# Attention results in a ring of six, transposed back by the batch, and row maxima transposed by VectorE

**Profile.** One profiled execution on the slowest core, in us unless ns is written; L12 is line 12 of the kernel. 1 busy time (PEld: TensorE's weight loads), 2 busy tenths in 40 slices (PEclk: granted clock), 3 DMA queues, 4 the chain that ended last, 5 costly groups with the idle time before them and its releaser, 6 DMA issues.

```text
span 323.4 us, 5887 instructions
## 1 busy us (share of the span) xinstructions
PE 248.2 (77%) x1999; PEld 164.0 (51%) x2000; DVE 187.7 (58%) x422; ACT 131.5 (41%) x218; POOL 72.4 (22%) x124
## 2 busy tenths in 40 slices
PE   4885788877787774366888537489999999999990
PEld 3454555545554442124677532135666656666570
DVE  3868777676696646652587759023544455454541
ACT  4451757476566774124567410033223223333220
POOL 8300000000050502540233358300222011222222
PEclk9999999999999997775899956599999999999997
DMA  6999162422252660728500002240000000000000
GB/s 213 329 295 292 27 253 65 134 65 67 64 150 84 163 197 1 212 82 261 211 3 0 1 13 93 63 126 21 16 18 2 1 12 16 16 16 16 9 11 3
DMA packets 17415, 29.29 MB, mean 91 GB/s; under 512 B 2092, under 2 KB 12910, under 8 KB 17392
## 3 DMA queue, kind: packets, MB, share of 16 engines
q1 hardware_dynamic: 15952, 25.81, 26.9%
q0 software_dynamic: 1440, 3.17, 2.7%
HBM read 19.69 MB, written 10.03 MB: 92 GB/s over the span
## 4 chain that ended last, share of the span: by engine, by line
PE 55%; DVE 16%; issue 10%; DMA 6%; POOL 5%; ACT 5%; SPq 2%; POOLq 0%; ACTq 0%; DVEq 0%
PE ps L1098 35%; PE ps L1412 3%; DVE arena L842 3%; PE ps L1219 2%; PE ps L1169 2%; POOL sorted L447 2%; DMA arena<-Wf 2%; ACT wf_hi L476 2%; PE ps L1104 2%; DMA arena<-arena 2%; POOL sorted L420 2%; DVE wf_lo L682 1%; SPq L333 1%; PE ps L1165 1%; DMA ring<-wqkvT 1%
## 5 line engine op out<-in xcount | busy, mean ns | idle before, releaser
L1098 PE MATMUL ps<-wf_hi,arena 128*128 x336 | 81.9, 329 | 2.6 <-DVE arena L1026 1.6
L1098 PE MATMUL ps<-wf_lo,arena 128*128 x168 | 55.2, 328 | 0.0
L1098 PEld LDWEIGHTS ps<-wf_hi,arena 128*128 128x128 f16 x336 | 32.8, 98 | 26.6 <-issue 6.5
L635 ACT ACTIVATE arena<-ps 128x512 f32<-128x512 f32 x22 | 13.2, 598 | 64.9 <-PE ps L1098 64.9
L1026 DVE SCALAR_TENSOR_TENSOR arena<-ps,arena 128x512 f32<-128x512 f32 x22 | 15.2, 692 | 24.4 <-ACT arena L635 13.5
L1104 PE MATMUL ps<-wf_hi,ones 128*128 128x512 f16 x51 | 19.0, 549 | 11.9 <-issue 6.8
L412 POOL TENSOR_SCALAR veps<-mv 128x2 f32<-128x2 f32 x4 | 2.6, 640 | 103.4 <-DVE mv L890 103.4
L682 DVE SCALAR_TENSOR_TENSOR wf_lo<-ring,wf_hi 128x1024 f16<-128x1024 f32 x17 | 20.4, 1218 | 7.2 <-ACT wf_hi L476 7.2
L1098 PE MATMUL ps<-xT_hi,arena 128*128 x88 | 20.3, 296 | 5.3 <-DVE arena L986 4.6
L1098 PEld LDWEIGHTS ps<-wf_lo,arena 128*128 128x128 f16 x168 | 16.4, 98 | 9.4
L1219 PE MATMUL ps<-arena 128*32 128x256 f32 (+1 forms) x256 | 13.7, 331 | 8.9 <-DVE arena L862 5.5
(11 more groups left out here) (203 smaller groups left out, 525.2 us busy)
## 6 DMA issues: line engine op xcount, KB each, us to landing
ring<-Wf SPq DMA_DIRECT2D x17, 512.0 KB, 4.0
sorted<-fill SPq DMA_DIRECT2D x1, 4515.0 KB, 22.7
arena<-Wf SPq DMA_DIRECT2D x7, 512.0 KB, 7.4
arena<-sorted SPq DMA_DIRECT2D x22, 129.0 KB, 2.1
sorted<-fill SPq DMA_DIRECT2D x1, 1419.0 KB, 7.6
ring<-xT SPq DMA_DIRECT2D x4, 256.0 KB, 5.2
X<-x_tok SPq DMA_DIRECT2D x1, 1024.0 KB, 7.8
ring<-ctxT SPq DMA_DIRECT2D x2, 512.0 KB, 3.8
```

The lines of the kernel that those rows point to most:

```text
L635: a.activation(sg[:, half * 512:(half + 1) * 512], ps[:, 2 * half, :], ACT.Silu, scale=1 / W_SCALE).then_inc(sg3, 1)
L1098: last = t.matmul(dst, xs(k), ws(k), start=(k == 0 and m == 0), stop=(k == nk - 1 and m == 2))
```

**Old kernel.**

- median of 3 runs: 329.6 us (328.85 to 330.39)
- profiled execution, its own time: 325.26 us
- its span: 323.4 us
- TensorE busy: 248.2 us, 77%
- VectorE busy: 187.7 us, 58%
- ScalarE busy: 131.5 us, 41%
- 88 to 96 us, inside the attention: TensorE 6.92, VectorE 7.65, ScalarE 5.46 of 8 us
- 104 to 112 us, likewise: TensorE 5.49, VectorE 5.63, ScalarE 4.49 of 8 us

**Computes.**

```python
def _L0_attn_ref(in_features, q_proj, k_proj, v_proj, o_proj):
    ...
    Q, K, V = (proj(q_proj), proj(k_proj), proj(v_proj))
    scores = jnp.einsum('bhqd,bhkd->bhqk', Q, K) / math.sqrt(d_k)
    causal = jnp.triu(jnp.ones((S, S), dtype=bool), k=1)
    scores = jnp.where(causal, -jnp.inf, scores)
    attn = jax.nn.softmax(scores, axis=-1)
    out = jnp.einsum('bhqk,bhkd->bhqd', attn, V)
    out = out.transpose(0, 2, 1, 3).reshape(B, S, D)
    return out @ o_proj.T
```

**Change tried.** Six buffers OS instead of one. ScalarE copies each step's result into the next of them, and in the second step of the following batch TensorE transposes back four steps' results for one tile of 128 queries, and later in the same step for the other tile; VectorE normalises 16 heads at once. The value products wait for the copy of the step before and no longer for its normalisation. The last batch's back transposes come after the loop and use two banks. The maxima of a batch are transposed in blocks of 32x32 by one VectorE instruction, a step earlier, and four DMAs put them in one row of QT for all heads; TensorE has no part in it. GpSimd clears that row of the odd heads in QT[0] before the buffer's second use.

```diff
-        OS = carve([S], F32)
+        OS = [carve([S], F32) for _ in range(RINGO)]
...
+        def back_bank(b, qt):
+            return (4, 5)[qt] if b == B - 1 else 7
...
             def max_rows(b):
                 sp.wait_ge(mT_done, b + 1)
-                for par in range(2):
-                    row = par * SLOT + 3 * DK
-                    sp.dma_start(QT[b % 3][row:row + 1, par::2, :],
-                                 mT[par * PAIRS:(par + 1) * PAIRS, :]).then_inc(m_row, 16)
+                if b == 0:
+                    sp.wait_ge(const_z, 1)
+                    sp.wait_ge(const_q2, 2)
+                row = 3 * DK
+                rows = QT[b % 3][row:row + 1, :, :].rearrange("o h (t k r) -> o k (h t) r", t=TB, r=32)
+                for k in range(4):
+                    sp.dma_start(rows[:, k], mT[b % 2][32 * k:32 * (k + 1), :]).then_inc(m_row, 16)
...
+            pool.wait_ge(st_rdy, 2 * NG)
+            g.memset(QT[0][DK * 2:SLOT, 1::2, :].bitcast(F32), 0.0).then_inc(row_z, 1)
...
             def o_copy(n):
                 act.wait_ge(av_rdy, n + 1)
-                if n >= 1:
-                    act.wait_ge(oS_rdy, n)
-                a.activation(OS, ps[:, 6, 0:S], ACT.Copy).then_inc(o_sb, 1)
+                if n >= RINGO:
+                    act.wait_ge(oS_rdy, TB * ((n - RINGO) // NG + 1))
+                a.activation(OS[n % RINGO], ps[:, 6, 0:S], ACT.Copy).then_inc(o_sb, 1)
...
             def max_T(b):
-                dve.wait_ge(mT_rdy, b + 1)
-                if b >= 1:
-                    dve.wait_ge(m_row, 32 * b)
-                v.tensor_copy(mT[0:2 * PAIRS, :], ps16(bank_mT(b), slice(0, 2 * PAIRS))[:, 0:S]).then_inc(mT_done, 1)
...
+                dve.wait_ge(maxed, 2 * NG * (b + 1))
+                if b >= 2:
+                    dve.wait_ge(m_row, 64 * (b - 1))
+                v.transpose(mT[b % 2], Mn[b % 2]).then_inc(mT_done, 1)
+
+            def outputs(b, qt):
+
+                o = ps[:, back_bank(b, qt), :].rearrange("p (h c) -> p h c", c=HEAD)
+                dve.wait_ge(oS_rdy, TB * b + qt + 1)
+                link(v.reciprocal(Or[:, qt, :], o[:, :, DK]))
+                if qt == 0 and b >= 1:
                     dve.wait_ge(oT_rdy, b)
...
+                v.tensor_tensor(On[:, qt, :].rearrange("p (h c) -> p h c", c=DK), o[:, :, 0:DK],
+                                Or[:, qt, :].unsqueeze(2).to_broadcast([P, H, DK]), ALU.mult).then_inc(o_norm, 1)
...
             for step in range(STEPS):
                 b, g = divmod(step, NG)
-                if step >= 2:
-                    outputs(step - 2)
+                if b >= 1 and g == 1:
+                    outputs(b - 1, 0)
+                    outputs(b - 1, 1)
                 if step + AHEAD < STEPS:
                     maxima(*divmod(step + AHEAD, NG))
-                if g == 3 and b + 1 < B:
+                if g == 2 and b + 1 < B:
                     max_T(b + 1)
...
             def values(n):
...
-                if g == 2 and b + 1 < B:
-                    pe.wait_ge(mT_done, b + 2)
                 if n >= 1:
-                    pe.wait_ge(o_norm, n)
+                    pe.wait_ge(o_sb, n)
...
+            def out_S(b, qt):
+
+                pe.wait_ge(o_sb, NG * (b + 1))
+                if back_bank(b, qt) == 7:
+                    if qt == 1:
+                        pe.wait_ge(o_norm, TB * b + 1)
...
+                for g in range(NG):
+                    last = t.transpose(ps[:, back_bank(b, qt), g * P:(g + 1) * P],
+                                       OS[(NG * b + g) % RINGO][:, qt * P:(qt + 1) * P], identF[:, :])
                 last.then_inc(oS_rdy, 1)
...
                 if step != 1:
                     scores_T(b, g)
-                if step >= 2:
-                    out_S(step - 2)
+                if b >= 1 and g == 1:
+                    out_S(b - 1, 0)
...
                 if b >= 1 and g == 1:
-                    out_T(b - 1)
-                if g == 3 and b + 1 < B:
-                    max_rows(b + 1)
+                    out_S(b - 1, 1)
                 if step >= 1:
                     values(step - 1)
+                if b >= 1 and g == 1:
+                    out_T(b - 1)
...
-            out_S(STEPS - 2)
             values(STEPS - 1)
-            out_S(STEPS - 1)
+            out_S(B - 1, 0)
+            out_S(B - 1, 1)
             out_T(B - 1)
             out_project(B - 1)
```

More of the change, by code:

```diff
@@ L32 @@
 HEAD = 32
+RINGO = 6
 VW = DK + 1
@@ L152, in build @@
         Pf = [carve([3, G * P], F32) for _ in range(2)]
-        OS = carve([S], F32)
+        OS = [carve([S], F32) for _ in range(RINGO)]
         On = carve([TB, D], F32)
-        Or = carve([TB * G], F32)
+        Or = carve([TB, H], F32)
         OT_hi = carve([TB, NK, P], F16)
         OT_lo = carve([TB, NK, P], F16)
-        Mn = [carve([TB, 2, PAIRS], F16) for _ in range(2)]
-        mT = carve([S], F16)
+        Mn = [carve([TB * H], F16) for _ in range(2)]
+        mT = [carve([TB * H], F16) for _ in range(2)]
         at[0] = 0
@@ L189, in build @@
         in_late = [sem(f"in_late{r}") for r in range(LATE)]
-        const_z, const_r, const_s, const_m, const_q2, fillrow = (sem(n) for n in (
-            "const_z", "const_r", "const_s", "const_m", "const_q2", "fillrow"))
+        const_z, const_r, const_s, const_m, const_q2, row_z, fillrow = (sem(n) for n in (
+            "const_z", "const_r", "const_s", "const_m", "const_q2", "row_z", "fillrow"))
         filled = sem("filled")
@@ L195, in build @@
         kT_rdy, qT_rdy, kT_done, q_even, q_odd = (sem(n) for n in ("kT_rdy", "qT_rdy", "kT_done", "q_even", "q_odd"))
-        s_rdy, maxed, mT_rdy, mT_done, m_row = (sem(n) for n in (
-            "s_rdy", "maxed", "mT_rdy", "mT_done", "m_row"))
+        s_rdy, maxed, mT_done, m_row = (sem(n) for n in (
+            "s_rdy", "maxed", "mT_done", "m_row"))
         st_rdy, exped, av_rdy, o_sb, oS_rdy, o_norm = (sem(n) for n in (
@@ L226, in build @@
         bank_kT, bank_qT = bank_qk, bank_v
+        def back_bank(b, qt):
+            return (4, 5)[qt] if b == B - 1 else 7
         def v_heads(tt):
             return Vs[:, tt, 0:H * VW].rearrange("p (h c) -> p h c", h=H)
-        def bank_mT(b):
-            return 7 if b == 0 else 6
         def stacked_at(step):
@@ L836, in maxima @@
                 n = NG * b + g
-                dst = Mn[b % 2][:, :, :, 2 * g:2 * g + 2].rearrange("p t r a -> p t a r")
+                dst = Mn[b % 2].rearrange("p (h t) -> p t h", t=TB)[:, :, G * g:G * (g + 1)]
+                if g == 0 and b >= 2:
+                    dve.wait_ge(mT_done, b - 1)
                 dve.wait_ge(s_rdy, 2 * n + 1)
-                v.tensor_reduce(dst[:, 0], ps[:, 0, :].rearrange("p (a r k) -> p a r k", a=2, r=2),
+                v.tensor_reduce(dst[:, 0], ps[:, 0, :].rearrange("p (a k) -> p a k", a=G),
                                 AX.X, ALU.max, negate=True).then_inc(maxed, 1)
@@ L842, in maxima @@
                 v.tensor_reduce(dst[:, 1],
-                                ps[:, 1:3, :].rearrange("p c (a r k) -> p (a r) c k", a=2, r=2),
+                                ps[:, 1:3, :].rearrange("p c (a k) -> p a c k", a=G),
                                 AX.XY, ALU.max, negate=True).then_inc(maxed, 1)
             def max_T(b):
-                dve.wait_ge(mT_rdy, b + 1)
-                if b >= 1:
-                    dve.wait_ge(m_row, 32 * b)
-                v.tensor_copy(mT[0:2 * PAIRS, :], ps16(bank_mT(b), slice(0, 2 * PAIRS))[:, 0:S]).then_inc(mT_done, 1)
[L852 to L859, removed]
+                dve.wait_ge(maxed, 2 * NG * (b + 1))
[7 more added lines that the diff above has]
+                if qt == 0 and b >= 1:
                     dve.wait_ge(oT_rdy, b)
-                dst = On[:, :, g * G * DK:(g + 1) * G * DK].rearrange("p q (a c) -> p q a c", c=DK)
-                v.tensor_tensor(dst, o[:, :, :, 0:DK], inv_sum.unsqueeze(3).to_broadcast([P, TB, G, DK]),
-                                ALU.mult).then_inc(o_norm, 1)
+                v.tensor_tensor(On[:, qt, :].rearrange("p (h c) -> p h c", c=DK), o[:, :, 0:DK],
+                                Or[:, qt, :].unsqueeze(2).to_broadcast([P, H, DK]), ALU.mult).then_inc(o_norm, 1)
             def o_lo(b):
@@ L944, in _ @@
                     proj_lo(projected_at(step))
-            outputs(STEPS - 2)
-            outputs(STEPS - 1)
+            outputs(B - 1, 0)
+            outputs(B - 1, 1)
             stats1(B - 2)
@@ L1115, in qkv @@
                       lambda k: wqkv_lo[:, k, 0:2 * D], NK).then_inc(proj_qk, 1)
-                if tt == 2 * TB:
-                    pe.wait_ge(mT_done, 1)
-                elif tt == NT - 1:
+                if tt == NT - 1:
                     pe.wait_ge(oT_lo, 1)
@@ L1157, in scores @@
                     pe.wait_ge(q_odd, TB * (b + 1))
+                    if b >= 3:
+                        pe.wait_ge(row_z, 1)
                 if n >= 1:
@@ L1173, in scores @@
```

(14 more changed lines are left out.)

**Outcome.** Change in run time: -1.5%.

The changed kernel takes 322.0 us (320.68 to 323.14) where the kernel before takes 329.23 us in the same comparison: ratio 0.9847, interval 0.9802 to 0.9893. Measured a second time it took 322.1 against 327.43 us, ratio 0.9843 (0.9768 to 0.9917). Some executions of a kernel fall in a slower state, and the ratios compare the fast ones alone, so a ratio need not be the quotient of the two medians beside it. By the ratios the change is faster by about 1.5%, 5 us, and not by the 7.2 us between the first two medians. Executions of one kernel spread over some 3 us and more, and the two profiled ones lie closer to each other than the medians: spans of 323.4 and 320.8 us.

The account below looks back on a forecast made before the run. The prediction took the loop as bound by TensorE, VectorE and ScalarE waiting for each other in fixed orders, with no engine full. It summed 329.6 - 6.7 + 2.5 = 325.4 us, range 321.0 to 330.0 us.

Parts of the forecast that it names:

- The gain in the loop: Loop of 16 steps, about 36 to 123 us: 6.7 us expected back of 11.2 us of TensorE idle time.
- four visible waits of TensorE: In the loop: before value products 5.5 us, back transposes 3.5, maxima's transposes 1.0, row's DMA 1.2; all removed or given slack.
- six tenths: Share of the loop's 11.2 us idle time expected back, 6.7 us, as VectorE and ScalarE are nearly as loaded as TensorE.
- The freed value products: In the loop, value products need only the copy of the step before; TensorE's 5.5 us wait for VectorE's normalisation goes.
- the two bursts of four transposes: Second step of a batch: VectorE must wait for them; loss counted within the idle time not expected back.
- the four tenths: Loop idle time not expected back: turns into waits for VectorE and ScalarE or is lost in a batch's second step.
- the case for the other side: VectorE's and ScalarE's orders set the steps, removed waits return, bursts cost about 1 us per batch: 332.1 us; slower, chance 0.14.
- The row at the start: Before batch 0: four DMAs about 3.1 us against 1.56 for two, less some 0.4 for the TensorE trip: 1.2 us added.
- The end: After the loop: 2 transposes and one pair become 8 transposes and two pairs, partly overlapped: 1.3 us added.
- everything behind the attention only shifts with its end: After the attention: the rest moves with the attention's end, so the terms add straight to the kernel's time.

**Why the prediction was right, and where its sum was not.**

**The outcome.** Forecast were 325.4 us, a range of 321 to 330, and faster with 0.72; measured were 322.0 us against 329.2 (ratio 0.985), again 322.1 against 327.4. Direction and range held. The main cause is that the row of maxima leaves a step earlier and without TensorE: with that part alone put into the kernel before, it took 323.9 us against 327.8 (ratio 0.989); with the other part alone, the six result buffers with the back transposes by the batch, there was no gain (ratio 1.003); and with VectorE's transpose of the maxima moved one step later in the changed kernel it took 331.3 against 322.1, 1% slower than the kernel before.

**The gain in the loop was sized at 6.7 us and came to 7.2, but from other places.** The forecast added up four visible waits of TensorE, 11.2 us: for the normalisation 5.5, for ScalarE's copy 3.5, for the row's DMA 1.2 and before the maxima's transposes 1.0. It took six tenths of them. Read from the second of the loop's 16 steps to the last value product, the three steps that end a batch (its boundaries) gained 7.3 us, the second steps of the batches lost 6.1, and all the rest gained 6.0. So the sum came near by terms that cancelled, which is luck. The step that failed is the boundary: it was priced by the 1.2 us that TensorE waited for the DMA and the 1.0 us before the maxima's transposes. Left out was the value products' wait for VectorE's copy of the maxima, 1.51, 1.50 and 0.42 us at the three boundaries, since both used one PSUM bank. The profile lists it as "issue", with no engine named, and the kernel's text shows the semaphore; the first of the three lies before 60 us, where the window that was read begins. The waits did not all go, either: at the last boundary TensorE waits 2.2 us for the row, where it had waited 1.2, and the back transposes still wait 2.3 us for ScalarE's copy in place of 3.5, since the last of a batch's four copies comes just before them (in the first batch at 67.89 us, and the transposes start at 68.33).

**The freed value products.** The forecast counted their 5.5 us of waits for the normalisation as the largest part. They went indeed, though 2.1 us for ScalarE's copy took their place, and the steps that are neither boundaries nor second steps sped up by 6.0 us, 2.3 of them between the last step's exponential and the last value product. But the two bursts of four transposes in a batch's second step had no price of their own in the forecast, which put them into the four tenths (4.5 us) that it did not expect back, and only the case for the other side gave them one, 1 us a batch. They measured 2.0 (15.75 us to 21.80 in three steps). The six buffers alone therefore gave nothing. The burst's cost is not one wait that can be filled: with the value products put ahead of the second burst, the second steps took 22.7 us against 21.8, and the kernel 324.5 us.

**The row at the start.** Forecast +1.2 us for four DMAs in place of two; measured -0.1 (5.32 us against 5.42 from the last reduction to the first scores). Two DMAs took 1.56 us to issue and four 2.52, not 3.1; the first product came 1.95 us after the end of the issue before and 1.30 us after it now; and VectorE's transpose of 0.21 us replaced TensorE's transposes and a copy. The Trainium skill, page "VectorE: DVE Perf Modes", section "The three transpose paths", says that VectorE transposes only blocks of 32x32, not a full tile. The kernel's layout agrees: one instruction of 0.21 us transposes the 128x32 tile as four such blocks, and one DMA carries the 32 partitions of each.

**The end.** Forecast +1.3 us for eight transposes and two pairs; measured +1.0 (3.44 against 2.42 us from the last value product to the next transpose). That everything behind the attention only shifts with its end did not quite hold: from the last value product to the end the profiled execution took 202.6 us against 200.8, so 0.8 us more than this term explains; the cause of those stays open.

**The other side's case,** 332.1 us because VectorE and ScalarE set the steps, did not come. VectorE's order fits the second steps of a batch as their limit, which no run isolated, and not the boundaries.

**What to carry to other kernels.**

When a small result must go through a DMA to reach its user, look first for the earliest point at which its inputs are complete, and at what else shares the bank or the order that it is handed over in: here one step of lead is worth about 8 us, a part of it through TensorE's clock, and at the start two more DMAs cost nothing. Where the steps are short, one step of lead may not cover the DMAs: at the last boundary TensorE still waits 2.2 us. Work gathered into one step of a batch saves waits in the other steps and can cost as much in its own (6.0 us gained and 6.1 lost here), so a decoupled buffer and its batching should be priced step by step. An idle time that the profile calls "issue" may be a semaphore wait; read the waits in the kernel at that line.

**What the runs showed of the hardware that was not expected.**

Four DMAs of 64-byte runs between places of SBUF issued in 2.41 to 2.52 us and two of 512-byte runs in 1.33 to 1.56, so 0.60 to 0.63 us for each of 2 KB in 32 runs, and 0.67 to 0.78 for each of 4 KB in 8.

TensorE's clock between 35 and 41 us was at its lower level (1.2 GHz; 0.51 and 0.54 granted) in both profiles of the changed kernel and at its higher one (2.4 GHz; 1.00) in that of the kernel with the maxima's part alone and in that of the changed kernel with the value products ahead of the second burst, which is the same up to there. All four had 2.08 us without work before it; the first step took 6.5 to 6.7 us in the one case and 4.6 in the other. So a stretch of 2 us can be followed by either level, and a profile pair may differ by 2 us for that alone. The Trainium skill, page "TensorE: Matmul & The Clock Gate", part 1 on the clock gate, says that the throttled state is the default and that how many products run slow varies from run to run of one kernel. The trace agrees with the second as far as it goes: equal instructions and equal idle time were followed by 0.51 and 0.54 in two profiles and by 1.00 in a third. No run here shows the first.
